# Graph attention, mixing and experts: rows to stored table parts in one pipeline over tiles

### What does this kernel compute?

```python
xn = _layernorm(x, axis=-1)
x_proj = (xn @ W).reshape(n, H, D)                      # 8 heads of 32
alpha_src = jnp.einsum('nhd,hd->nh', x_proj, a_src)
e = alpha_src[row] + alpha_dst[col]
m = jax.ops.segment_max(e, col, num_segments=n)
e_exp = jnp.exp(e - m[col])
s = jax.ops.segment_sum(e_exp, col, num_segments=n)
att = e_exp / (s[col] + 1e-16)
gnn = jax.ops.segment_sum(att[:, :, None] * x_proj[row], col, num_segments=n)
x = x + gnn + mix(xn)                                   # mix: linear attention over all rows
x = x + ffn(_layernorm(x))                              # 16 experts, the best two of each row
```

### What was edited?

The three blocks become one. Each tile goes through normalizing (ScalarE), transposing (PE), moving (ScalarE), projecting (PE), exponential (ScalarE), weighing (DVE, from PSUM) and the split into three parts (ScalarE and DVE), each step one slot behind the one ahead of it; the stores of the table start inside the pipeline. The shift is no longer the maximum over all rows but a bound from the weights, the root of 256 times the summed squares of the projected `a_src`, which PE adds to the product as an extra matmul. The rows of x are loaded first, in seven groups, into another tile; copies and shifts of the edge list go out on GpSimd's queue. The reciprocal root of the variance is a power on GpSimd. Two pieces move into the edge block: the centring of `wkvT`, and the preparation of the quads.

```diff
-  (three blocks: setup | normalize, project | weigh, split, store)
+  # sync
+  for g in range(GROUPS):
+      sp.dma_start(acc[:, g * G:g * G + tiles, 0:C], x[...]).then_inc(x_in[g], 16)
+      ...
+  for t in range(TILES):
+      sp.wait_ge(xnT_ready, t + 1)
+      sp.dma_start(xnT_d[t, :, :], xnT[:, t % 4, :]).then_inc(kept[t % 4], 16)
+      ...
+      if t >= G + 4 and (t - 4) % G == 0:
+          keep_rows(t - 4 - G, t - 4)
...
+  # gpsimd
+  def deviations(g):
+      pool.wait_ge(var_ready, g + 1)
+      at = rstd[:, g * G:(g + 1) * G]
+      pool.tensor_tensor(at, at, halves[:, 0:G], ALU.pow).then_inc(dev_ready, 1)
...
+  shift_lists(dst_win, dst_rows)
+  deviations(1)
+  pool.wait_ge(tiles_known, 1)
...
+  # tensor
+  def project(t):
+      pe.wait_ge(xnT_ready, t + 1)
+      if t > 1:
+          pe.wait_ge(weighed, t - 1)
+      to = bank[2 + t % 2]
+      pe.matmul(to[:, 0:ROW], xnT[:, t % 4, 0:P], wext[:, 0, 0:ROW], start=True, stop=False)
+      pe.matmul(to[:, C:ROW], ones[:, :], bound[:, :], start=False, stop=False)
+      pe.matmul(to[:, 0:ROW], xnT[:, t % 4, P:C], wext[:, 1, 0:ROW], start=False, stop=True).then_inc(proj_done, 1)
...
+  # scalar
+  def norm(t):
+      act.wait_ge(shift_ready, t // G + 1)
+      ...
+      act.activation(xn[:, t % 2, :], acc[:, t, 0:C], ACT.Identity, bias=shift[:, t:t + 1],
+                     scale=rstd[:, t:t + 1]).then_inc(xn_ready, 1)
+  def weight(t):
+      act.wait_ge(proj_done, t + 1)
+      ...
+      act.activation(y[:, t % YS, C:ROW], bank[2 + t % 2][:, C:ROW], ACT.Exp).then_inc(w_ready, 1)
+  def high(t):
+      act.wait_ge(weighed, t + 1)
+      act.copy(parts[:, t, 0, :], y[:, t % YS, :]).then_inc(high_kept, 1)
+  def middle(t):
+      act.wait_ge(rest_kept, t + 1)
+      act.copy(parts[:, t, 1, :], y[:, t % YS, :]).then_inc(mid_kept, 1)
+  for s in range(SLOTS_F):
+      for step, late in ((norm, 0), (move_in, 1), (weight, 2), (high, 3), (middle, 4)):
+          if 0 <= s - late < TILES:
+              step(s - late)
+      ...
...
+  # vector
+  count_tiles()
+  for s in range(SLOTS_F):
+      for step, late in ((weigh, 2), (rest, 3), (lowest, 4)):
+          if 0 <= s - late < TILES:
+              step(s - late)
+      if s + AHEAD < TILES:
+          stat(s + AHEAD)
+      if s % G == 4 and s // G + 1 < GROUPS:
+          spread_of(s // G + 1)
+      if s % G == 6 and s // G + 1 < GROUPS:
+          shift_of(s // G + 1)
+      if s == 6:
+          place_tiles()
+      if s == 16:
+          place_windows()
...
   # edge block, vector
   targets(0, 0)
   targets(0, 1)
+  centre()
   keys_values(0, 0)
...
+  prepare_quads()
   period(0, True)
```

More of the change, by code:

```diff
@@ L239, in build @@
             stats = keep_ab("stats", [P, TILES, 6])
-            mean = keep_ab("mean", [P, TILES])
-            rstd = keep_ab("rstd", [P, TILES])
-            small = keep_ab("small", [P, TILES])
+            mv = keep_ab("spread1", [P, TILES, 2])
+            rstd, shift = keep_ab("rstd", [P, TILES]), keep_ab("shift1", [P, TILES])
+            halves = keep_ab("halves", [P, 2 * G])
+            wide_sq = keep_ab("wide_sq", [P, 2, HEADS])
+            reach, root = (keep_ab(n, [1, HEADS]) for n in ("reach", "root"))
+            bound = keep_ab("bound", [P, HEADS])
             node_g, node_q = keep_ab("node_g", [P, 4 * FETCHED]), keep_ab("node_q", [P, QUADS])
-            node_col = keep_ab("node_col", [P, HEADS_OF])
             place_g = keep_ab("place_g", [P, 4 * FETCHED])
@@ L264, in build @@
-            ends = acc_f[:, 768:768 + ECH * P].bitcast(I32).rearrange("p (c e) -> p c e", e=P)
+            gdst_f, gsrc_f = dst_g[:, :, :].bitcast(F32), src_g[:, :, :].bitcast(F32)
+            pairs_of = keep_ab("pairs_of", [P, 2, ETILES], I32)
+            falls = pairs_of[:, 1, :].bitcast(F32)
+            xn = keep_ab("xn", [P, 2, C])
+            xnT = keep_ab("xnT", [P, 4, C])
+            YS = 4
+            y = keep_ab("y", [P, YS, ROW])
             endsf = keep_ab("endsf", [P, ECH])
-            cmp = acc_f[:, 2048:2048 + HEADS_OF * P * ECH]
@@ L280, in build @@
             windows_known, windows_got = early_sem("windows_known"), early_sem("windows_got")
-            XCH = (TILES - 1) // 4
+            xn_ready, xn_turned, xnT_ready = early_sem("xn_ready"), early_sem("xn_turned"), early_sem("xnT_ready")
+            kept = [early_sem(f"kept{m}") for m in range(4)]
+            proj_done, w_ready, weighed = early_sem("proj_done"), early_sem("w_ready"), early_sem("weighed")
+            high_kept, rest_kept = early_sem("high_kept"), early_sem("rest_kept")
+            mid_kept, low_kept = early_sem("mid_kept"), early_sem("low_kept")
+            table_out = early_sem("table_out")
+            cols_f, cols_t, falls_ready = early_sem("cols_f"), early_sem("cols_t"), early_sem("falls_ready")
+            SLOTS_F = TILES + 4
+            AHEAD = 9
             with nc.Block() as block:
@@ L285, in _ @@
                     full, whole = (ETILES - 1) * P, (ETILES - 1) // P
[L286 to L302, removed]
@@ L311, in _ @@
[L311 to L331, removed]
+                    for g in range(GROUPS):
+                        tiles = G if g < GROUPS - 1 else G - 1
+                        sp.dma_start(acc[:, g * G:g * G + tiles, 0:C],
+                                     x[g * G * P:(g * G + tiles) * P, :].rearrange("(t p) c -> p t c", p=P)).then_inc(x_in[g], 16)
+                        if g == 0:
+                            sp.wait_ge(padded, 1)
+                            last_of = dst[0:full].rearrange("(t e) -> t e", e=P)[:, P - 1:P]
+                            left = ETILES - 1 - whole * P
+                            with nc.allow_non_contiguous_dma(reason="830 numbers"):
+                                sp.dma_start(ends[:, 0:whole].unsqueeze(2),
+                                             last_of[0:whole * P, :].rearrange("(c p) e -> p c e", p=P)).then_inc(ends_in, 16)
+                                sp.dma_start(ends[0:left, whole:whole + 1], last_of[whole * P:ETILES - 1, :]).then_inc(ends_in, 16)
@@ new lines, in _, with keep_rows @@
+                    sp.wait_ge(last_zero, 1)
+                    sp.dma_start(acc[0:LAST, TILES - 1, 0:C], x[(TILES - 1) * P:N, :]).then_inc(x_in[GROUPS - 1], 16)
+                    tab = table.rearrange("(t p) c -> p t c", p=P)
+                    rows = parts_f.rearrange("p (t c) -> p t c", c=WIDE)
+                    def keep_rows(a, z):
+                        sp.wait_ge(low_kept, z)
+                        sp.dma_start(tab[:, a:z, :], rows[:, a:z, :]).then_inc(table_out, 16)
+                    stores = 0
@@ L333, in _ @@
+                    for a, z in ((stores * G, TILES - 4), (TILES - 4, TILES)):
+                        keep_rows(a, z)
+                        stores += 1
+                    for m in range(4):
+                        sp.wait_ge(kept[m], 16 * (TILES // 4 + (m == 0)))
+                    sp.wait_ge(wext_kept, 16)
+                    sp.wait_ge(table_out, 16 * stores)
                 @block.gpsimd
@@ L347, in _, with shift_lists @@
                     steps.done(pool.tensor_copy(below_h[:, :], below_f))
[L348 to L355, removed]
+                    pool.wait_ge(copied, 32)
+                    pool.wait_ge(tail_out, 32)
+                    def shift_lists(win, rows):
+                        listed = rows.rearrange("t e -> (t e)")
+                        placed = win.rearrange("(a t) e -> a (t e)", a=SHIFTS)
+                        for a in range(SHIFTS):
+                            pool.dma_start(placed[a, :].rearrange("(n b) -> n b", n=16),
+                                           listed[STEP * a:STEP * a + WINDOWS * P].rearrange("(n b) -> n b", n=16)
+                                           ).then_inc(shifted, 16)
+                    shift_lists(dst_win, dst_rows)
+                    deviations(1)
                     pool.wait_ge(tiles_known, 1)
@@ L359, in _ @@
                                                 bass.IndirectOffsetOnAxis(ap=tile_i[:, c:c + 1], axis=0)).then_inc(heads_got, 16)
+                    shift_lists(src_win, src_rows)
+                    deviations(2)
+                    pool.wait_ge(order_in, 32)
+                    for q in range(2):
+                        pool.tensor_copy(pairs_of[:, q, :].bitcast(F32), pairs_of[:, q, :]).then_inc(falls_ready, 1)
+                    deviations(3)
+                    pool.wait_ge(windows_known, 1)
@@ new lines, in _, with windows @@
+                    pool.wait_ge(shifted, 2 * 16 * SHIFTS)
+                    def windows(rows, win, at, chunks):
+                        for c in range(chunks):
+                            pool.indirect_dma_start(rows[:, c, :], None, win,
+                                                    bass.IndirectOffsetOnAxis(ap=at[:, c:c + 1], axis=0)).then_inc(windows_got, 16)
+                    windows(dst_g, dst_win, win_g, GCH)
+                    deviations(4)
```

(172 more changed lines are left out.)

457 lines of the change are left out of this document (149 added, 308 removed).

### What does the profiler show before the change?

The page is one execution under the profiler, slowest core; times in us unless marked ns, Lnnn a source line. Parts: engine busy times, 40 slices in busy tenths (PEclk is TensorE's granted clock), DMA queues, the critical chain, the costliest instruction groups (busy, mean ns, idle before and its releaser), DMA issues. The chain is left out here.

```text
span 1952.5 us, 34129 instructions
## 1 busy us (share of the span) xinstructions
PE 1502.4 (77%) x9524; PEld 1179.8 (60%) x9524; DVE 900.0 (46%) x2154; ACT 543.6 (28%) x1442; POOL 997.3 (51%) x992
## 2 busy tenths in 40 slices
PE   1840888888887999999998887882699999999100
PEld 1630554444455887777777465561599999999100
DVE  6479434444445655555551545543122222222488
ACT  0455322222222333332321023233133333333100
POOL 1434777777777778787876023435133333332000
PEclk7875999999998999999999555555799999999655
DMA  9515666666665554445545332334656487764442
GB/s 329 167 61 195 171 168 168 171 172 175 173 170 152 139 135 133 135 133 138 137 133 134 104 92 81 121 108 117 204 182 227 156 277 239 265 219 156 151 160 84
DMA packets 179411, 313.85 MB, mean 161 GB/s; under 512 B 22961, under 2 KB 119285, under 8 KB 178956
## 3 DMA queue, kind: packets, MB, share of 16 engines
q0 software_dynamic: 51168, 154.61, 28.5%
q1 hardware_dynamic: 125804, 156.17, 24.6%
q10 hardware_dynamic: 2400, 2.62, 0.4%
HBM read 315.86 MB, written 60.78 MB: 193 GB/s over the span
## 5 line engine op out<-in xcount | busy, mean ns | idle before, releaser
L775 POOL DMA_INDIRECT got<-table,idx x627 | 681.8, 1087 | 217.0 <-issue 147.4
L877 PE MATMUL bank<-got,onehot 128*128 128x264 bf16 x1881 | 298.2, 280 | 81.0 <-DMA got<-table,idx 78.4
L925 PE MATMUL bank<-region,kvz 128*128 128x264 bf16 x2352 | 305.9, 275 | 0.0
L877 PEld LDWEIGHTS bank<-got,onehot 128*128 128x128 bf16 x1881 | 170.8, 99 | 175.0 <-DMA got<-table,idx 115.9
L1907 POOL DMA_INDIRECT moe_d<-region,goal x114 | 112.2, 984 | 292.0 <-DVE region L1887 288.6
L925 PEld LDWEIGHTS bank<-region,kvz 128*128 128x128 bf16 x2352 | 226.6, 98 | 28.4
L1862 ACT ACTIVATE region<-bank,b1T 128x128 f32<-128x128 f32 x456 | 130.4, 368 | 335.9 <-PE bank L1818 335.9
L808 ACT CAST kvz<-bank 128x392 bf16<-128x392 f32 x256 | 124.5, 486 | 293.5 <-PE bank L914 292.0
L1887 DVE TENSOR_TENSOR region<-bank,b_bc 128x256 f32<-128x256 f32 x114 | 48.4, 425 | 330.3 <-PE bank L1828 330.3
L1531 POOL DMA_INDIRECT slots_x<-region,slot x98 | 98.3, 1003 | 192.7 <-issue 96.6
L886 PE MATMUL bank<-kvz,region 128*128 128x512 f32 x392 | 183.0, 611 | 0.4
(11 more groups left out here) (277 smaller groups left out, 2006.3 us busy)
## 6 DMA issues: line engine op xcount, KB each, us to landing
region<-in_L_ffn_w SPq DMA_DIRECT2D x116, 512.0 KB
kvz<-in_L_ffn_w SPq DMA_DIRECT2D x112, 512.0 KB
region<-slots_x SPq DMA_DIRECT2D x114, 128.5 KB, 3.5
region<-xnT_d SPq DMA_DIRECT2D x98, 128.0 KB, 2.4
region<-moe_d SPq DMA_DIRECT2D x6, 1792.0 KB, 7.6
got<-table,idx POOLq DMA_INDIRECT x627, 3.2
table<-region SPq DMA_DIRECT2D x7, 1386.0 KB
xnT_d<-region SPq DMA_DIRECT2D x49, 128.0 KB
```

The source lines that it names most:

```text
L775: pool.indirect_dma_start(got[:, i, :, :].rearrange("p q c -> p (q c)"), None, table, bass.IndirectOffsetOnAxis(ap=idx[:, u, i:i + 1], axis=0)
L877: m = pe.matmul(bank[u][:, 0:ROW], onehot[:, i, :], got[:, i, q, :], start=i == 0 and q == 0, stop=i == SLICES - 1 and q == PARTS - 1)
L925: m = pe.matmul(bank[4 + u][:, 0:ROW], pair_counts[u][:, t, :], parts[:, t, q, :], start=t == 0 and q == 0, stop=t == TILES - 1 and q == P ...
```

### How long did it take before?

| what | value |
|---|---|
| median of 3 runs (lowest to highest) | 1948.43 us (1946.64 to 1949.23) |
| the profiled execution, its own time | 1953.98 us |
| its span | 1952.5 us |
| PE busy | 1502.4 us (77%) |
| GpSimd (POOL) busy | 997.3 us (51%) |
| DVE busy | 900.0 us (46%) |
| ScalarE (ACT) busy | 543.6 us (28%) |
| gathers of the table, POOL L775 | 681.8 us in 627 |

### What did the forecast say?

Three serial stages ahead of the first gather, each bound by another engine, were taken to delay the gathers; overlapping them gains 40 us, 9 are given back: 1948 - 40 + 9 = 1917 us, between 1900 and 1938.

### Did it help?

Run time went down by 2.4%.

| what | before | after |
|---|---|---|
| median (lowest to highest) | 1948.83 us (1946.64 to 1949.38) | 1899.77 us (1897.58 to 1905.37) |
| ratio after to before, 95% interval | | 0.9755 (0.973 to 0.9779) |
| the profiled execution, its own time | 1953.98 us | 1897.58 us |
| its span | 1952.5 us | 1896.1 us |
| first gather starts | 194.0 us | 146.7 us |

The kernel is 49.1 us faster by the medians; the measured median lies 0.2 us under the forecast range's lower bound of 1900 us. The spans differ by 56.4 us, more than the medians, since the profiled execution of before was longer than any of its four timed ones and that of after was the shortest of its four.

The account below looks back on a forecast made before the run.

Parts of the forecast that it names:

- What bounds the stages: Ahead of the gathers, loading (60 us), projecting (67 us, PE) and weighing (60 us, DVE) run serially, bound by different engines.
- That nothing behind the stages gets shorter: From the first gather on, the change shortens nothing; the gain is only how much earlier the gathers start, 40 us.
- The start of the gathers, forecast at 154 us by 2.1 us a slot: Pipeline ahead of the gathers: 53 slots take 111 us, other work 25, 7 and 11; start at 154 instead of 194 us.
- GpSimd's multiplication beside the subtractions: In the split, DVE's subtractions took 0.61 us beside it; a 256-wide one without it took 0.43 us.
- The 9 us given back: Edge block: centring the weights delays the first key projection, preparing quads stalls the first dense period some 6 us; together 9.
- The way to the other side: Pipeline bound by ScalarE, DVE and PE hand-overs: 3.2 us a slot, gathers at 212 us, end near 1975; slower 0.05.

### Why was the prediction nearly right, and which of its terms failed?

The cause of the outcome is that the stages ahead of the gathers overlap: the first gather of the stored table starts at 146.7 instead of 194.0 us, 47.3 us earlier, and the kernel ends 49.1 us earlier by the medians. With the same steps but no lag between them, so that only one tile was in work at a time, the gathers started at 351.4 us and the kernel took 2100.44 us.

The change also made DVE's work ahead of the gathers lighter, 101.0 instead of 131.6 us busy. In the weighing stage this is worth little, by an estimate from the traces: 47 subtractions of the kernel before took 0.84 instead of 0.42 us beside GpSimd's multiplications, some 20 us, but DVE now does the 49 weighings itself, at 0.34 us each some 17. How the 47.3 us divide between the overlap and the lighter work, no run shows.

- **What bounds the stages.** Held: projecting kept PE busy for 59.69 of 67 us and weighing kept DVE busy for 56.91 of 60, one after the other; in the pipeline all three compute engines are busy for over 41 of 48.1 us. GpSimd was misread as idle until the gathers: it was busy for 37.35 of the 60 us of weighing, with the multiplications.
- **That nothing behind the stages gets shorter.** Not refuted. A shorter edge block, 863.5 against 871.5 us from first to last gather, seemed to speak against it. But the kernel before, with nothing changed but 64 idle bytes a partition, showed 860.2 us in an execution of 1943.98 us while its median stayed at 0.9996 of before. Whether the changed kernel's median gather instruction, 947 to 949 ns in all traces of it and its variants against 953 to 957, has a cause of its own stays open.
- **The start of the gathers, forecast at 154 us by 2.1 us a slot.** The sum came out 7 us too late, and the length of a slot in it was right only by luck. It added up the durations of instructions. In the trace the next one starts before the record of the last one ends: DVE's passes follow each other at 0.34 us where each lasts 0.43, and an undisturbed slot took 1.45 us. The timeline of the kernel before showed that distance already. The Trainium skill says why in Perfetto Trace Analysis, Optimizing Scalar/DVE Operations: the access overhead of an instruction shows in a profile at about twice what it keeps the engine busy, since the half that waits for the write to be acknowledged overlaps with the next instruction. The trace agrees in kind, with 0.09 of 0.43 us on DVE and 0.50 of 1.95 us on ScalarE in a slot.
- **What was not foreseen there.** The forecast had no stalls, and these took back what the short slots saved. The first 23 tiles were normalized 3.1 us apart and the other 26 1.7 us apart. 53 slots of 1.45 us would be 77 us; from the first normalizing at 20.9 us to the end of the last subtraction at 140.1 us it took 119.2. The forecast had 143 us for that end, 3 too late, so two errors nearly cancelled. The other 4 us are behind it: turning the lists, the last store and the barrier took 6.6 us, not 11. Up to 140 us ScalarE waited 12.9 us for PE's projections, 8.3 for DVE's weighing, and 7.4 and 3.4 for buffers of transposed rows. With six such buffers instead of four the last two waits shrank to 0.4 us, the gathers started at 134.0 us, 12.7 earlier, and the kernel took 1892.92 us.
- **GpSimd's multiplication beside the subtractions.** Held: without it they took 0.43 us, as the forecast took from an operation of like size. What it cost was hidden in a mean: the 0.61 us of the kernel before were 0.84 beside the multiplication and 0.42 behind it.
- **The 9 us given back** for centring and quads. This term failed, though the stalls came and were longer than charged: the first projection of keys started 6.6 us later after the first gather than it had (8.2 against 1.6), and the first matmuls of the dense sums 8.7 us later after the last projection than before (17.9 against 9.2). They did not reach the end. The gain is 43 to 53 us by the interval of the ratio, and the gathers start 47.3 us earlier, so at most some 4 us were given back. With the arithmetic on the quads left out the span fell by 1.0 us, and first to last gather by 2.2. In the dense stage PE waited 12.7 us for gathered rows, against 22.0 in the kernel before and 17.0 in the padded one, which fits with rows fetched ahead during the stalls; no run isolates it. GpSimd sets the length of that block: of the 863.5 us, its gathers and the gaps between two of them take 671.3 and 149.6, and it waits 43.5 us for PE (busy, mean; then idle time and what ended it):

```profile
L735 POOL DMA_INDIRECT got<-table,idx x627 | 671.3, 1071 | 208.9 <-issue 149.6 <-PE bank L841 43.5 <-ACT idx L749 15.8
```

- **The way to the other side**, a pipeline bound by its hand-overs at 3.2 us a slot. Its pace came for the first 23 tiles, 3.1 us, though only in part by hand-overs, as ScalarE also waited for buffers and for a DVE that was counting tiles. It ended with them: from 92 to 140 us ScalarE waited for 4.8 us in all. Without any lag between the steps it holds throughout, at 6.5 us a tile.

The forecast of 1917 us was thus 17 us too high: some 7 by the start of the gathers, 9 by the give-back that wasn't there.

### What carries over to other kernels?

Size a slot of a software pipeline by the distance between starts in a trace, not by the sum of durations, and then look for what interrupts it: here waits for PE and DVE, and stores of its buffers that share a queue with the loads. Look at the timeline behind a mean, which can mix two lengths. Work moved behind a stage's true bound, here GpSimd's gathers, can stall another engine and still cost too little to be seen. Two traces of one kernel each are too few to explain a difference of half a per cent.

### What did the runs show of the hardware?

GpSimd and DVE can hold each other up for a whole instruction. The kernel before shows it most plainly: 47 subtractions of DVE in a row took 0.84 us each while GpSimd multiplied, and 0.42 us each as soon as it had done. In the timeline of the changed kernel a small cast on GpSimd, which took 0.29 us in the kernel before, ends with a long comparison of DVE:

```profile
22.13 3.98 DVE L610 TENSOR_TENSOR region<-endsf,node_q 128x3584 f32<-128x3584 f32 x1
...
22.43 3.83 POOL L397 CAST below_h<-region 128x128 bf16<-128x128 f32 x1
```

The other way round, DVE's subtractions of 0.43 us take 1.15 and 1.10 us beside two casts of GpSimd:

```profile
63.47 1.15 DVE L599 TENSOR_TENSOR y<-y,region 128x264 f32<-128x264 f32 x1
64.55 1.10 DVE L603 TENSOR_TENSOR region<-y,region 128x264 bf16<-128x264 f32 x1
```

```profile
63.47 1.90 POOL L419 CAST pairs_of<-pairs_of 128x831 f32<-128x831 int32 x2
```

The Trainium skill describes this in SBUF — State Buffer, Who interferes with whom: a DVE instruction with two SBUF inputs contends with a GpSimd instruction that reads SBUF, since the two engines share a pair of ports, held as an exclusive lock. The trace agrees, with the cast's end at 26.26 us behind the comparison's at 26.11.

A power of 7 numbers a partition took GpSimd 1.5 us each of the seven times, 3.5 times the 0.43 us of a subtraction of 264 numbers on DVE.
